# Fused attention and ternary feed-forward on 8 cores: weight rounding cut into quarters, weight sums and transfer issues moved, four token pairs loaded ahead

### Which function is being tuned?

```python
def ln(x): return (x - mean(x)) / sqrt(var(x) + 1e-5)      # over the last axis

def attention(x):                     # x: 16384 x 1024, one head of 1024
    q, k, v = x @ Wq.T + bq, x @ Wk.T + bk, x @ Wv.T + bv
    return softmax(q @ k.T / 32) @ v

def bitlinear(x, W, b):
    ws = max(mean(abs(W)), 1e-5)
    Wq = clip(round(W / ws), -1, 1) * ws
    xs = max(abs(x), per row)
    xq = clip(round(x * 127 / xs), -128, 127) * xs / 127
    return xq @ Wq.T + b

x = x + ln(attention(ln(x)))
x = x + ln(bitlinear(gelu(bitlinear(ln(x), W1, b1)), W2, b2))   # 1024 -> 4096 -> 1024
```

### What was edited?

- Rounding (`quantise`): a piece is done as two halves of 1024 columns, two operations each. Three of the four go ahead of the step's first maximum on VectorE, the last one behind it. Before, both whole operations stood ahead of the step's last maximum. The rounding now takes steps 87 to 118.
- Sums of |W|: 32 pieces over steps 60 to 84, mostly one a step, behind the exponentials of the first tile.
- Issues: the stores and loads of x and of `xn_scr` go from ScalarE to SyncE, those of the weight stream from SyncE to GpSimd.
- Key transposes: in pass 2, and for each group's first pair, `turn` moves from behind `turn_p(s, 0)` to ahead of it in the next step.
- GpSimd's sums of keys signal after each operation, and TensorE waits for each only where it reads it.
- Set-up: four token pairs are loaded at once (two of them into room of `tb0`, `tb1`), both weight casts are on ScalarE.
- End of a pass: the factors and the division of z are split, the stores of z and the loads of rounded W1 are spread over the last steps.

```diff
-SUM0 = 61
-QNT0 = 80
+SUM0 = 60
+WSC = 85
+QNT0 = 87
+def sum_slot(n):
+    return SUM0 + 4 * n // 5
+def sums_of(s):
+    return [n for n in range(32) if sum_slot(n) == s]
...
 # GpSimd, step s
+                    for n in sums_of(s):
+                        if n < 30:
+                            eng.wait_ge(a_ws, n + 1)
+                            stream(n + 2)
+                    if QNT0 <= s < QNT0 + 30:
+                        eng.wait_ge(d_wo, s - QNT0 + 1)
+                        stream(s - QNT0 + 34)
...
 # TensorE, step s
                     if p == 0:
-                        eng.wait_ge(g_t, 4 * (g + 1))
+                        for i in range(4):
+                            eng.wait_ge(s_k[i], 32 * (g + 1))
...
+                    if p == 0:
+                        eng.wait_ge(g_t, 16 * g + 13)
                     strip(D, p, 4, lambda i: tt[:, 0, i, :], True).then_inc(p_m5, 1)
...
 # VectorE
-                def quantise(i):
+                def quantise(i, step):
...
+                    h_ = slice((step // 2) * 1024, (step // 2) * 1024 + 1024)
+                    if step % 2 == 0:
+                        eng.tensor_scalar(out=out[:, h_], in0=src[:, h_],
+                                          scalar1=wsc[:, 4 + o:5 + o],
+                                          scalar2=None, op0=ALU.is_lt,
+                                          saturate=False).then_inc(dve, c.up())
+                    else:
+                        eng.wait_ge(dve, c.n)
+                        ins = eng.scalar_tensor_tensor(out=out[:, h_], in0=src[:, h_],
+                                                       scalar=wsc[:, 2 + o:3 + o],
+                                                       in1=out[:, h_], op0=ALU.is_gt,
+                                                       op1=ALU.subtract, saturate=False)
...
+                    weights = QNT0 <= s < QNT0 + 32
+                    if weights:
+                        for step in range(3):
+                            quantise(s - QNT0, step)
...
                     eng.reduce_max(out=cm[:, 0, 0:1], in_=A[:], axis=AX).then_inc(dve, c.up())
+                    if weights:
+                        quantise(s - QNT0, 3)
...
-                    if QNT0 <= s < QNT0 + 32:
-                        quantise(s - QNT0)
...
 # ScalarE, norm(kap)
-                    eng.wait_ge(a_norm, 2 * kap + 2)
-                    for b in range(2):
-                        eng.dma_start(out=xn_scr[token_tile(kap, b)],
-                                      in_=vt(kap, b)).then_inc(s_xst[q], 16)
...
 # ScalarE, step s
+                    for n in sums_of(s)[:-1]:
+                        absolute(n)
                     eng.wait_ge(p_m6, s + 1)
                     if s:
                         eng.wait_ge(d_c12, s)
                     eng.copy(out=sc[:, 0, :], in_=B[:]).then_inc(a_t2, 1)
...
                     exponential(s, 0, 0)
                     exponential(s, 0, 1)
                     alpha(s, 0)
+                    for n in sums_of(s)[-1:]:
+                        absolute(n)
...
 # SyncE, step s (behind turn_p(s - 1, 1))
+                    kap = s + 4
+                    if 8 <= kap < NK and (kap >= NKX or kap % 4 == 0):
+                        g = kap // 4
+                        if kap >= NKX:
+                            eng.wait_ge(s_v[kap % 2], 32 * ((kap - NKX) // 2 + 1))
+                        if kap % 4 == 0:
+                            eng.wait_ge(p_m4, 4 * (g - 1))
+                        turn(kap)
+                    kap = s + 5
+                    if NKX <= kap < NK:
+                        load_v(kap)
...
-                        for i in range(16):
+                    if s >= 124:
+                        for i in range(4 * (s - 124), 4 * (s - 124) + 4):
...
+                    if 8 <= kap < NKX:
+                        eng.wait_ge(a_norm, 2 * kap + 2)
+                        if kap + 2 < NKX:
+                            load_x(kap + 2)
+                        store_x(kap)
                     turn_p(s, 0)
...
+                    if 8 <= kap < NKX and kap % 4:
                         turn(kap)
```

More of the change, by code:

```diff
@@ L171, in build_program, with xs, x_here @@
         tb = [tb0, tb1]
+        xk = [at(f"xk{i}", [P, 2, E], F32, offset=o + 16384)
+              for i, o in enumerate((r_k0, r_k1))]
+        def xs(kap, b):
+            return xk[kap - 2][:, b, :] if kap in (2, 3) else xb[:, kap % 2, b, :]
+        def x_here(kap):
+            if kap in (2, 3):
+                return s_xk[kap - 2], 32
+            return s_x[kap % 2], 32 * max(1, kap // 2)
         wst = at("wst", [P, 8, E], F32, offset=r_v + 8192)
@@ L245, in build_program @@
         s_x = [sem(f"s_x{i}") for i in range(2)]
+        s_xk = [sem(f"s_xk{i}") for i in range(2)]
         d_var = sem("d_var")
@@ L377, in sums, with stream @@
                                       op=ALU.subtract).then_inc(g_t, 1)
+                def stream(n):
+                    i = n % 32
+                    if i < 16:
+                        src = w1t[i // 2 * P:(i // 2 + 1) * P, i % 2 * 2048:i % 2 * 2048 + 2048]
+                        dst = wstream[:, n % 2, :]
+                    else:
+                        r0 = (i - 16) * 2 * P
+                        src = w2t[r0:r0 + 2 * P, :].rearrange("(a p) m -> p a m", a=2)
+                        dst = wstream[:, n % 2, :].rearrange("p (a m) -> p a m", a=2)
+                    eng.dma_start(out=dst, in_=src).then_inc(s_ws[n % 2], 16)
                 for kap in range(8):
@@ L390, in _ @@
                         powers(s + 6)
+                    if s == SUM0 - 1:
+                        eng.wait_ge(a_norm, 2 * NKX)
+                        stream(0)
+                        stream(1)
+                    for n in sums_of(s):
+                        if n < 30:
+                            eng.wait_ge(a_ws, n + 1)
+                            stream(n + 2)
+                    if s == WSC:
+                        eng.wait_ge(a_ws, 32)
+                        stream(32)
+                        stream(33)
+                    if QNT0 <= s < QNT0 + 30:
+                        eng.wait_ge(d_wo, s - QNT0 + 1)
+                        stream(s - QNT0 + 34)
                     if s == 124:
@@ L596, in _, with chunk_max @@
                 c = Count()
[L599 to L605, removed]
+                def chunk_max(i):
                     eng.wait_ge(s_w[i % 4], 32 * (i // 4 + 1))
                     k = (2 * i) % 8
-                    eng.tensor_copy(out=wk_bf[:, i, :], in_=wst[:, k, :]).then_inc(dve, c.up())
                     eng.reduce_max(out=rmx[:, 1, i:i + 1], in_=wst[:, k, :], axis=AX,
@@ L611, in _ @@
                     eng.reduce_max(out=rmx[:, 0, i:i + 1], in_=wst[:, k + 1, :], axis=AX,
-                                   apply_absolute_value=True).then_inc(dve, c.up())
-                    eng.wait_ge(dve, c.n)
-                    eng.sem_inc(d_cast, 1)
+                                   apply_absolute_value=True).then_inc(d_cast, 1)
+                chunk_max(0)
+                eng.wait_ge(s_bias, 160)
+                eng.tensor_copy(out=bqbf[:], in_=bqcol[:]).then_inc(d_bq, 1)
+                for i in range(1, 8):
+                    chunk_max(i)
+                eng.wait_ge(d_cast, 8)
                 eng.tensor_single_scalar(out=rmx[:, 2, :], in_=bqcol[:], scalar=-1.0,
@@ L702, in _ @@
                 evacuate(7)
-                evacuate(9)
                 nmr(0)
                 stats(1)
-                evacuate(11)
-                evacuate(13)
+                evacuate(9)
                 nmr(1)
                 stats(2)
+                evacuate(11)
+                nmr(2)
+                stats(3)
+                evacuate(13)
+                nmr(3)
                 evacuate(15)
-                nmr(2)
-                for kap in range(3, 8):
+                eng.tensor_tensor(out=bv2[32:33, :], in0=bvf[32:33, :], in1=bv2[32:33, :],
+                                  op=ALU.subtract).then_inc(dve, c.up())
+                for kap in range(4, 8):
                     stats(kap)
@@ L762, in reference_of, with exponents @@
                                           op=ALU.subtract).then_inc(d_dd, 1)
-                def final(p, h, a):
-                    t = h * 8 + 2 * p + a
-                    n = h * 8 + 2 * p + a
+                def exponents(p, h):
+                    for a in range(2):
+                        t = h * 8 + 2 * p + a
+                        n = h * 4 + p
+                        if n:
+                            eng.wait_ge(a_f, 2 * n - 1 + a)
+                        eng.tensor_scalar(out=fc[:, a, 0:1], in0=mh[:, t, 15:16],
+                                          scalar1=kcol[:, 1:2], scalar2=None,
+                                          op0=ALU.mult).then_inc(d_f1, 1)
@@ L792, in quantise @@
-                def quantise(i):
+                    if n:
```

(79 more changed lines are left out.)

170 lines of the change are left out of this document (60 added, 110 removed).

### What did one profiled run look like?

The page is one execution under the profiler, slowest core; times in us unless marked ns, Lnnn a source line. Parts: engine busy times, 40 slices in busy tenths (PEclk is TensorE's granted clock), DMA queues, the critical chain, the costliest instruction groups (busy, mean ns, idle before and its releaser), DMA issues.

```text
span 2738.6 us, 38963 instructions; the slowest of 8 cores (2708.0 to 2738.6 us)
## 1 busy us (share of the span) xinstructions
PE 2386.5 (87%) x10468; PEld 1030.3 (38%) x10468; DVE 1649.7 (60%) x3507; ACT 1151.2 (42%) x2194; POOL 665.3 (24%) x647
## 2 busy tenths in 40 slices
PE   4599999999999998778988888888997869999998
PEld 2244344434344343333433333333443324444443
DVE  5346666666666655444466665666553567777775
ACT  2345555555555545444432323323333334444443
POOL 1233333333333332222322222222231000000000
PEclk9799999999999999898998888888998979999999
DMA  5827778777777779988676666666567544333332
GB/s 176 223 54 189 188 186 179 183 189 187 187 180 182 189 161 249 201 208 190 156 172 157 156 162 163 165 158 156 118 127 142 145 98 80 85 82 78 77 66 65
DMA packets 731815, 418.38 MB, mean 153 GB/s; under 512 B 651728, under 2 KB 651728, under 8 KB 727120
## 3 DMA queue, kind: packets, MB, share of 16 engines
q1 hardware_dynamic: 672640, 272.72, 47.3%
q10 hardware_dynamic: 57168, 138.44, 15.6%
q0 software_dynamic: 1792, 4.73, 0.8%
HBM read 201.86 MB, written 56.62 MB: 94 GB/s over the span
## 4 chain that ended last, share of the span: by engine, by line
PE 35%; DVE 20%; issue 16%; ACT 15%; DMA 6%; ACTq 5%; DVEq 1%; SPq 1%; POOL 1%; POOLq 0%
PE bank L477 16%; PE bank L492 12%; ACT vr L1092 5%; DMA pt<-pbuf 5%; ACT pbuf L1145 3%; PE bank L566 3%; PE bank L555 2%; DVE cm L881 2%; DVE s L900 2%; DVE mh L752 2%; ACTq L1103 2%; DVE hh L985 2%; ACT hq L1299 2%; ACTq L1097 2%; DVE wo L801 2%
## 5 line engine op out<-in xcount | busy, mean ns | idle before, releaser
L492 PE MATMUL bank<-vr,pt 128*128 128x512 f16 x4096 | 991.7, 386 | 78.5 <-DMA pt<-pbuf 78.2
L477 PE MATMUL bank<-kb,qs 128*128 128x512 f16 x2048 | 566.2, 402 | 107.1 <-ACT bank L1190 100.5
L492 PEld LDWEIGHTS bank<-vr,pt 128*128 128x128 f16 x4096 | 404.2, 99 | 586.5 <-issue 125.5
L736 DVE SCALAR_TENSOR_TENSOR z<-z,al,bank 128x512 f32<-128x512 f32 x480 | 354.9, 745 | 303.7 <-PE bank L492 293.9
L1145 ACT ACTIVATE pbuf<-bank,nb,kcol 128x512 f16<-128x512 f32 x256 | 199.6, 780 | 715.7 <-DVE nb L757 715.7
L477 PE MATMUL bank<-tb,qs 128*128 128x512 f16 x1536 | 422.4, 400 | 48.3 <-DVE cm L847 48.1
L365 POOL TENSOR_TENSOR tb<-kb 128x512 f16<-128x512 f16 x128 | 148.4, 1159 | 1177.7 <-DMA kb<-vr 1156.5
L477 PEld LDWEIGHTS bank<-kb,qs 128*128 128x128 f16 x2048 | 203.1, 102 | 398.2 <-issue 199.9
L477 PEld LDWEIGHTS bank<-tb,qs 128*128 128x128 f16 x1536 | 152.7, 102 | 264.8 <-issue 115.6
L555 PE MATMUL bank<-w1a,xqt 128*128 128x512 fp8e4 x896 | 219.9, 386 | 34.7 <-DVE h L978 22.3
L1212 ACT COPY sc<-bank 128x512 f32<-128x512 f32 x128 | 75.1, 587 | 398.5 <-PE bank L477 289.9
(11 more groups left out here) (134 smaller groups left out, 2279.3 us busy)
## 6 DMA issues: line engine op xcount, KB each, us to landing
xb<-x_in ACTq DMA_DIRECT2D x108, 512.0 KB, 4.6
xn_scr<-vr ACTq DMA_DIRECT2D x128, 256.0 KB, 2.5
vr<-xn_scr ACTq DMA_DIRECT2D x128, 256.0 KB, 3.4
wstream<-w1t SPq DMA_DIRECT2D x32, 1024.0 KB, 6.8
wstream<-w2t SPq DMA_DIRECT2D x32, 1024.0 KB, 6.8
xb<-x_in SPq DMA_DIRECT2D x20, 512.0 KB, 5.2
w_scr<-wo SPq DMA_DIRECT2D x32, 256.0 KB, 6.7
xr<-x_in SPq DMA_DIRECT2D x16, 512.0 KB, 4.6
```

The source lines that it names most:

```text
L477: mm = eng.matmul(out[:], qs[:, p, slot, i, :], src(i), start=(first and i == 0), stop=(i == 3), skip_group_check=True)
L492: mm = eng.matmul(ZB[b][:], pt[:, a, s % 2, kt, :], vt(kap, kt // 4)[:, half * 512:half * 512 + 512], start=(kt == 0), stop=(kt == 7))
L736: eng.scalar_tensor_tensor(out=dst, in0=dst, scalar=al[:, a, s % 2:s % 2 + 1], in1=ZB[b][:], op0=ALU.mult, op1=ALU.add).then_inc(d_z, 1)
```

### How fast was the old version?

| | us |
|---|---|
| median of 3 runs | 2750.28 (2743.8 to 2956.81) |
| profiled execution, slowest core | 2740.13 |
| its span | 2738.6 |
| PE busy in the span | 2386.5 (87%) |
| DVE busy | 1649.7 (60%) |
| ACT busy | 1151.2 (42%) |
| POOL busy | 665.3 (24%) |

### What happened to the run time?

The kernel now needs 7.2% less time.

| | before | after |
|---|---|---|
| median | 2747.04 us (4 runs) | 2542.76 us (4 runs, 2534.86 to 2564.58) |
| ratio to before | | 0.9279, 95% interval 0.9200 to 0.9358 |
| span of the profiled execution | 2738.6 us | 2563.0 us |
| PE / DVE / ACT / POOL busy, us | 2386.5 / 1649.7 / 1151.2 / 665.3 | 2338.6 / 1697.0 / 1156.2 / 707.4 |

Some executions are slower whatever the kernel (one of the four before took 2956.81 us), with one die at a lower granted clock where its cores are on record; the ratios and the times of the experiments leave those out, and where only such a profile exists it is read on the four cores of the other die.

What follows compares the result with a forecast made beforehand. TensorE is full only where none of the small results passed between the four engines is late. Gains of 122, 44, 50, 12 and 10 us sum to 238 us; 2750 - 238 = 2512 us, range 2450 to 2600 us.

Steps and rivals of the forecast that it cites:

- Rounding: Steps with weight rounding: moving it off the stretch ahead of the last maximum gives 14.1 us a step, 122 us less.
- Sums of |W|: 25 steps with one or two pieces each: 14.4 us a step, 44 us less.
- Set-up: Start of the kernel, with four token pairs at hand: 10 us less.
- the feed-forward: The feed-forward part of the kernel: touched little, with 0 us forecast.
- Normalising steps: Pass 1, without four transfer issues on ScalarE ahead of the copy of B: 13.4 us a step, 50 us less.
- the end of pass 2: End of pass 2, 61 us of matmuls in 100: spreading loads and stores gives 12 us.
- The strongest way to a slower kernel: GpSimd and SyncE block in order on late streams or stores: 4 us in some 110 steps, about 2810 us; slower 0.02.

### Why was the prediction right, and where it was off?

The time fell from 2747 to 2543 us where 2512 us was forecast, with a range of 2450 to 2600 us. The main cause is the place of the weight rounding on VectorE, as forecast. Two whole operations of 3.6 us together stood between the second tile's scores and its last maximum. ScalarE waited up to 7.8 us for the exponentials' input, its next copy came late with them, TensorE idled about 3 us a step for that copy, and the mean granted clock over 200 us was 0.88. With the rounding alone changed in the old kernel, the time fell from 2745.4 to 2614.9 us (-130 us), and the 32 steps from 17.6 to 13.6 us; between two stretches of 200 us without and with it, which differ by 4.4 us a step, 2.5 us were idle time and 1.9 us the clock. With the rounding alone put back in the new kernel the time rose to 2668.1 us (+125 us). Quarters left at the old place took 18.4 us a step, so it is the place and not the cutting. That is well over half of the 204 us.

That the total came within 31 us is in part luck. Over the median cores rounding, normalising and sums together gave 69 us less than forecast, and the set-up and the feed-forward 23 us more, for which the prediction had no reason.

Point by point:

- Rounding, forecast -122 us, 14.1 us a step. In the changed kernel -107 us at 14.2 us a step: the step time was right, the old one was taken 0.3 us too high. The forecast took three quarters ahead of the first maximum as 2.5 us; they took 3.0 us, and all four 4.3 us instead of 3.6. In the old kernel nothing was lost by it: with the rounding alone changed, a step took 13.6 us. In the changed kernel the 0.6 us more goes with a wait of TensorE for transposes of probabilities (0.7 us a step against 0.1 us) and a clock of 0.98 instead of 1.00; what delays them was not tried.
- Normalising steps, forecast -50 us by taking four transfer issues off ScalarE. The mechanism was right. The wait of ScalarE's copy of bank B (banks A and B hold scores) fell from 2.04 to 0.23 us, and with the issues put back it was 2.04 us again and steps 3 to 57 took 843 us against 780 us on the same chip. The size was off, -20 us measured: 13.4 us was forecast for each of some 56 steps, and three in four took 13.2 us, but the first of each group of four took 15.9 us. What failed is that the prediction gave no price to the moved key transposes of a group's first pair, which the changed kernel issues one step later. With those transposes alone put back, the first steps took 13.7 us and the stretch 741 us, 23 us less, which makes -43 us, near the forecast. TensorE's idle time then fell from 3.0 to 1.6 us a group. How the late transposes cause it stays open in part: GpSimd's sums of keys then run beside small operations of VectorE in a group's first step (0.15 us became 1.06 us), but in sum these were stretched about as much with the transposes put back (2.6 against 2.8 us a group).
- Sums of |W|, forecast -44 us from 14.4 us in each of 25 steps. Measured -20 us for the 29 steps that don't round. The step that failed is to count steps 60 to 65 as steps with sums. They are the turn of the passes, where pass 1 ends and pass 2 starts, and took 107 us before and 110 us after, where 14.4 us each would have been 86. Steps 62 to 65 stayed at 18 to 19 us even with the weights' traffic cut to almost nothing. TensorE's waits changed kind there. In steps 61 to 65 it waited 3.7 us a step for transposes of probabilities before and 1.0 us after, but 0.3 us before and 2.0 us after for ScalarE's copy of bank A. Between the second tile's scores and its last maximum, where the rounding stood before, VectorE has the sums of the new queries in both kernels, and in the changed one also the division of z, which stood behind that maximum before. So the change took the rounding out of this place and put the division there; that this is the cause is read from the program and the timeline below, not tried. Away from the turn, 66 to 76, a step fell from 17.6 to 14.8 us, close to the 14.4 forecast.
- What made the steps with sums long the prediction did not say; it only took fewer pieces a step as cheaper. With two pieces a step behind the exponentials, cutting each load from 1 MB to 8 KB took a step from 16.6 to 13.8 us, so the traffic cost 2.8 us, through transposes that land late. TensorE's wait for them in steps 66 to 76 was 3.0 us a step before, 1.9 us with two pieces a step behind the exponentials, 1.2 us with the pieces spread as well, and none without the traffic. Of the gain, what is the place on ScalarE and what the spreading can't be split further, as those kernels ran at different clocks.
- Set-up, forecast -10 us, measured -23 us; the end of pass 2 -12 us as forecast, in its last two steps, where single cores differ by up to 15 us before; the feed-forward with step 127 -10 us, forecast 0. None of these was tried apart. In the set-up the waits of TensorE for the turned keys, 35.4 us before, are gone from the longest waits, which fits four token pairs loaded at once.
- The strongest way to a slower kernel was put as a late weight stream or store that holds up GpSimd and SyncE because they block in order, at 4 us in each of some 110 steps and 2810 us in all. It did not come to pass. The 2810 us did not follow from its own terms either: 4 us in each of 110 steps are 440 us, and less the whole forecast gain of 238 us that is 202 us on top of 2750, or 2952 us. What the traces show in small is something else: in steps 69, 73 and 77, behind steps with two sums, transposes landed late beside two weight loads, and the step took 20 to 22 us.

The turn of the passes in the changed kernel, core 5: the exponentials behind the last maximum (L1223), and TensorE behind the copy (L1268):

```profile
1041.11 0.78 ACT L1223 ACTIVATE pbuf<-bank,nb,kcol 128x512 f16<-128x512 f32 x1 [7.05 <-DVE nb L824]
...
1043.59 1.87 PE L530 MATMUL bank<-kb,qs 128*128 128x512 f16 x4 [4.18 <-ACT bank L1268]
```

The changed kernel, core 0, in step 69 (timeline, the wait of TensorE in 1116 to 1139 us, and the time from issue to landing of the transpose of L1437):

```profile
1116.20 1.10 POOL L415 DMA_DIRECT2D wstream<-w1t  x2
...
1116.31 1.23 SPq L1437 DMA_TRANSPOSE pt<-pbuf  x1
...
1117.64 11.39 SPq L1395 DMA_TRANSPOSE kb<-vr  x2
...
1129.50 3.57 PE L545 MATMUL bank<-vr,pt 128*128 128x512 f16 x8 [7.12 <-DMA pt<-pbuf]
```

```profile
PE bank L545 <- DMA pt<-pbuf: 7.1, 1, 7.1
```

```profile
DMA to landing us min/median/max: 12.9/12.9/12.9
```

The weights are issued from GpSimd and the transposes from SyncE, and yet the transposes are late. The one that TensorE waits for was issued ahead of the two key transposes, 0.11 us behind the first weight load, and landed 12.9 us later. The 11.39 us that SyncE then spends on the two key transposes hold up the next transpose of probabilities to 1130.28 us, but TensorE does not wait for that one. Over all cores and steps 60 transposes of probabilities were issued with two weight loads under way or about to start and took 8.3 us to land (median); 1538 with none took 3.7 us. The Trainium skill, "DMA: Bandwidth & Descriptors", section "Issuing engines are not separate DMA queues", says that transfers from all issuing engines run on the same 16 DMA engines and interleave. The trace agrees, with these 8.3 against 3.7 us.

### What carries over to other kernels?

Look in each step for the operation whose result another engine turns into the next step's input, and move long side work out of the stretch ahead of it, into a gap where the engine that does it waits for TensorE anyway; 3.6 us moved so gave 4 us a step here, though the work itself grew to 4.3 us. When a transfer or a transpose is moved in a queue, ask which engine its landing starts and what that engine then runs beside. Look at what is under way when a transfer that an engine awaits is issued: TensorE waited 7 us for a small transpose that went out between two 1 MB pieces, and the issue from another engine did not shield it.

### What did the runs show of the hardware that was not expected?

- A subtraction of one column on VectorE took 0.15 us alone and 1.06 us beside one of GpSimd's sums of keys, with which it ended.
- SyncE needed 2.6 us to issue two DMA transposes with no weight load under way, 9.14 and 11.39 us behind two 1 MB loads issued by GpSimd. A transpose of probabilities issued between such loads landed after 12.9 us, and TensorE waited 7.1 us for it.
- With TensorE idling 3 us in each step of 17.8 us the granted clock over 200 us was 0.88, with 97% busy it was 1.00. So 1.9 us of the 4.4 us a step between these two rows are the clock.
